# Layer 0 attention: one load queue at the start, first projections split by high and low weights

## The diff under test

- Loads: the context tiles and the identity matrix move from ScalarE's queue to SP's. The first key and value weights come as one load of 512 KB instead of two of 256 KB with the query weights between them. The order on SP is now: tokens, key and value weights of group 0, identity, both contexts, query weights of group 0, key and value weights of group 1, the two head gains, then the rest as before.
- First weights: the key half no longer has its own cast and difference; both halves are cast and subtracted in one instruction of 1,024 columns.
- ScalarE casts group 1's key and value weights ahead of the first key normalisation, and copies the first values ahead of the first query normalisation.
- TensorE: a key projection takes its two passes with high weights before it waits for the low weights. Query projections do the four high-weight passes and then the two low-weight ones; for the first two steps all high-weight passes come before all low-weight ones. The first value projection moves ahead of the first queries. Two more filler matmuls are issued, one ahead of the keys and one ahead of the queries.

```diff
-            if n == 0:
-                pe.wait_ge(s_k0h, 1)
-                pe.wait_ge(s_k0l, 1)
-            elif b == 0:
-                pe_W(pe, g, KV)
-            for m, (i, j) in enumerate(PASSES):
+            if b == 0:
+                pe.wait_ge(s_wh[KV], g + 1)
+            for m, (i, j) in enumerate(((0, 0), (1, 0), (0, 1))):
+                if m == 2 and b == 0:
+                    pe.wait_ge(s_wl[KV], g + 1)
...
+        def pe_FQ(pe, n, parts=(0, 1)):
             g, b = divmod(n, B)
+            if 0 in parts:
+                wait(pe, s_qn[0], before(n))
+                wait(pe, s_xl, B if n == 1 else b + 1)
+                if b == 0:
+                    pe.wait_ge(s_wh[Q], g + 1)
+                for k in range(KC):
+                    for x in (xh[b], xl[b]):
+                        nc.tensor.matmul(made(n, 0), x[:, k, :], c.wh[:, w_columns(g, Q, k)], start=k == 0 and x is xh[b], stop=False)
+            if 1 in parts:
+                if b == 0:
+                    pe.wait_ge(s_wl[Q], g + 1)
+                for k in range(KC):
+                    last = nc.tensor.matmul(made(n, 0), xh[b][:, k, :], c.wl[:, w_columns(g, Q, k)], start=False, stop=k == KC - 1)
+                last.then_inc(s_qk[0], 1)
...
-            if n == 0:
-                pe_W(pe, 0, KV)
...
-                (sem, dst, src), *gains = (first for first in c.first if first[0] is not c.s_identity)
-                sp.dma_start(dst, src).then_inc(sem, 16)
-                for i in range(2):
-                    at = KV * PW + i * W
-                    sp.dma_start(c.raw[:, first_keys(i)], c.dram["L0_attn"][:, at:at + W]).then_inc((s_k0, s_raw[0][KV])[i], 16)
-                    if i == 0:
+                for n, (sem, dst, src) in enumerate(c.first):
+                    if n == 1:
+                        load_w(0, KV)
+                    sp.dma_start(dst, src).then_inc(sem, 16)
+                    if n == 1:
+                        for b in range(B):
+                            sp.dma_start(cf[b][:], c.dram["ctxT"][b]).then_inc(s_ctx[b], 16)
                         load_w(0, Q)
-                load_w(1, KV)
-                for sem, dst, src in gains:
-                    sp.dma_start(dst, src).then_inc(sem, 16)
+                        load_w(1, KV)
...
-                c.pe_keep_clock(psY[:], 2)
+                c.pe_keep_clock(psY[:], 3)
                 pe_FK(pe, 0)
                 pe_FK(pe, 1)
+                pe_FV(pe, 0)
                 wait(pe, s_xl, B)
-                c.pe_keep_clock(spare, 6)
-                pe_FQ(pe, 0)
-                pe_FQ(pe, 1)
-                pe_FV(pe, 0)
+                c.pe_keep_clock(spare, 7)
+                for part in range(2):
+                    for n in range(B):
+                        pe_FQ(pe, n, (part,))
                 pe_FV(pe, 1)
...
-                dve_W0(dve, 0)
+                dve_W(dve, 0, KV)
                 for b in range(B):
                     dve_X(dve, b)
                 dve_F1(dve, 0, 1)
                 dve_W(dve, 0, Q)
-                dve_W0(dve, 1)
                 dve.wait_ge(c.s_first, c.n_first)
...
-                for sem, dst, src in c.first:
-                    if sem is c.s_identity:
-                        act.dma_start(dst, src).then_inc(sem, 16)
-                for b in range(B):
-                    act.dma_start(cf[b][:], c.dram["ctxT"][b]).then_inc(s_ctx[b], 16)
                 nc.scalar.preload_act_table_set("natural_log_exp_and_others")
-                act_W0(act, 0)
+                act_W(act, 0, KV)
                 for b in range(B):
                     act_A(act, b)
                 act_F(act, 0, 1)
                 act_W(act, 0, Q)
+                act_W(act, 1, KV)
                 act.wait_ge(s_nothing, 3)
                 act_R(act, 0, 1)
-                act_W0(act, 1)
                 act_F(act, 0, 0)
-                act_W(act, 1, KV)
+                act_V(act, 0)
                 act_R(act, 0, 0)
                 act_F(act, 1, 1)
                 act_F(act, 1, 0)
-                act_V(act, 0)
                 act_V(act, 1)
```

More of the change, by code:

```diff
@@ L501, in l0_attention @@
         s_ch, s_cl = S("context_high"), S("context_low")
-        s_k0 = S("first_key_weights_loaded")
-        s_k0h, s_k0l = S("first_key_weights_high"), S("first_key_weights_low")
         s_qk = [S("q_made"), S("k_made")]
@@ L559, in pool_W @@
             low_W(pool, nc.gpsimd, g, part)
[L561 to L576, removed]
         def pe_W(pe, g, part):
@@ L636, in pe_FK @@
             last.then_inc(s_qk[1], 1)
-        def pe_FQ(pe, n):
+        def pe_FQ(pe, n, parts=(0, 1)):
             g, b = divmod(n, B)
[L641 to L650, removed]
+            if 0 in parts:
[12 more added lines that the diff above has]
+                last.then_inc(s_qk[0], 1)
         def pe_FV(pe, n):
```

## The computation

```python
x = x + _L0_xattn_ref(_layernorm(x, axis=-1), ctx_1024, Wq, Wk, Wv, Wo, gq, gk)
...
def _L0_xattn_ref(hidden_states, encoder_hidden_states, Wq, Wk, Wv, Wo, gq, gk):
    q = (hidden_states @ Wq).reshape(B, Sq, H, D)
    k = (encoder_hidden_states @ Wk).reshape(B, Skv, H, D)
    v = (encoder_hidden_states @ Wv).reshape(B, Skv, H, D)
    q = rmsnorm(q, gq)
    k = rmsnorm(k, gk)
    scores = jnp.einsum('bqhd,bkhd->bhqk', q, k) * scale
    attn = jax.nn.softmax(scores, axis=-1)
    out = jnp.einsum('bhqk,bkhd->bqhd', attn, v)
    return out.reshape(B, Sq, H * D) @ Wo
```

## Where the time went without the edit

| | us |
|---|---|
| median of 3 runs (335.05 to 337.47) | 335.31 |
| the profiled execution | 336.4 |
| span of its slowest core | 334.6 |
| spans of the eight cores | 332.9 to 334.6 |

### Profiler output for the unedited kernel

The page is one execution under the profiler, slowest core; times in us unless marked ns, Lnnn a source line. Parts: engine busy times, 40 slices in busy tenths (PEclk is TensorE's granted clock), DMA queues, the critical chain, the costliest instruction groups (busy, mean ns, idle before and its releaser), DMA issues. The chain is left out here.

```text
span 334.6 us, 7040 instructions; the slowest of 8 cores (332.9 to 334.6 us)
## 1 busy us (share of the span) xinstructions
PE 301.5 (90%) x2407; PEld 243.4 (73%) x2423; DVE 238.0 (71%) x539; ACT 180.0 (54%) x437; POOL 177.7 (53%) x186
## 2 busy tenths in 40 slices
PE   7587799999999997988999999889989899899994
PEld 3356699998589864856899999547665566499993
DVE  4556677776477879675768874575778767579995
ACT  3257667775275557834576664134442356275640
POOL 1069933255136579933053797679724750106881
PEclk9799899999999999999999999999999999999999
DMA  7576820528200049006815200580000000172000
GB/s 159 210 230 180 215 69 2 167 118 248 44 1 2 1 106 319 18 1 190 266 52 217 66 1 2 164 262 2 2 1 2 0 2 2 58 228 96 0 2 31
DMA packets 12524, 31.25 MB, mean 93 GB/s; under 512 B 4165, under 2 KB 8009, under 8 KB 10570
## 3 DMA queue, kind: packets, MB, share of 16 engines
q1 hardware_dynamic: 11770, 29.17, 29.2%
q0 software_dynamic: 288, 1.44, 1.7%
q10 hardware_dynamic: 432, 0.20, 0.2%
HBM read 30.54 MB, written 0.26 MB: 92 GB/s over the span
## 5 line engine op out<-in xcount | busy, mean ns | idle before, releaser
L129 DVE TENSOR_TENSOR moe_wl<-moe_raw,moe_wh 128x768 fp32r<-128x768 f32 x35 | 34.9, 999 | 3.6 <-ACT moe_wh L121 3.6
L121 ACT CAST moe_wh<-moe_raw 128x768 fp32r<-128x768 f32 x45 | 37.2, 833 | 0.0
L1575 ACT ACTIVATE L_pT<-L_psE 128x1024 f32<-128x1024 f32 x20 | 20.5, 1024 | 25.4 <-PE L_psE L1539 25.4
L3199 POOL TENSOR_TENSOR L1moe_hl<-L1moe_hf,L1moe_hh 128x256 fp32r<-128x256 f32 x22 | 20.1, 923 | 25.2 <-ACT L1moe_hh L3239 22.5
L1554 DVE TENSOR_REDUCE L_mxp<-L_psS 128x8 f32<-128x1024 f32 (+2 forms) x24 | 24.7, 1042 | 7.7 <-PE L_psS L1525 7.5
L547 POOL TENSOR_TENSOR moe_wl<-moe_raw,moe_wh 128x1024 fp32r<-128x1024 f32 x9 | 22.5, 2502 | 14.0 <-ACT moe_wh L537 13.4
L129 POOL TENSOR_TENSOR moe_wl<-moe_raw,moe_wh 128x768 fp32r<-128x768 f32 x12 | 22.1, 1842 | 2.5 <-DVE L3moe_hl L2484 2.2
L537 POOL CAST moe_wh<-moe_raw 128x1024 fp32r<-128x1024 f32 x9 | 9.7, 1090 | 20.7 <-PE l_psY L727 20.7
L737 DVE TENSOR_REDUCE l_ss<-l_sq 128x4 f32<-128x512 f32 x16 | 10.4, 681 | 13.5 <-ACT l_sq L779 13.5
L3038 PE MATMUL L1moe_psGU<-L1in_xh,moe_wh 128*128 128x256 f32 x88 | 18.1, 287 | 0.8 <-issue 0.6
L3038 PE MATMUL L1moe_psGU<-L1in_xh,moe_wl 128*128 128x256 f32 x88 | 17.6, 281 | 0.0
(11 more groups left out here) (506 smaller groups left out, 1049.8 us busy)
## 6 DMA issues: line engine op xcount, KB each, us to landing
moe_raw<-in_L_pack SPq DMA_DIRECT2D x14, 1152.0 KB, 9.3
moe_raw<-in_L_attn SPq DMA_DIRECT2D x11, 512.0 KB, 7.1
moe_raw<-in_L_pack SPq DMA_DIRECT2D x2, 768.0 KB, 5.5
L1moe_spread<-in_c_gate_spread POOLq DMA_DIRECT2D x1, 1152.0 KB, 11.2
moe_raw<-in_L_attn SPq DMA_DIRECT2D x2, 256.0 KB, 6.3
moe_raw<-in_L_pack SPq DMA_DIRECT2D x1, 384.0 KB, 4.4
x<-in_x SPq DMA_DIRECT2D x1, 256.0 KB, 3.2
w_L1q<-in_L_xattn_Wq SPq DMA_DIRECT2D x1, 256.0 KB
```

What stands on the lines that cost most here:

```text
L121: copy(self.c.wh[:, s], self.c.raw[:, s]).then_inc(self.s_hi, 1)
L129: ops.tensor_tensor(self.c.wl[:, s], self.c.raw[:, s], self.c.wh[:, s].bitcast(F32), ALU.subtract).then_inc(self.s_lo, 1)
L1575: nc.scalar.activation(pT[m % 2][:], psE[:], ACT.Exp, scale=SCALE).then_inc(s_ex, 1)
L3199: nc.gpsimd.tensor_tensor(hl[u % SETS][:], hf[u % HF][:], hh[u % SETS][:].bitcast(F32), ALU.subtract).then_inc(s_hl, 1)
```

## Forecast, written ahead of the run

The prediction took a serial start, not an engine's throughput, to bound the kernel where the change acts. Its terms, -3.0 + 0.5 - 0.3 - 1.7 + 0.1 = -4.4 us, gave 330.9 us, range 329.3 to 333.4 us.

## Timing with the edit

New time over old: 0.9932, so faster.

The changed kernel takes 333.56 us (median of 10 runs, 332.14 to 335.08), the kernel before 335.58 us (median of 10, 334.69 to 337.47). The ratio is 0.9932, with an interval of 0.9904 to 0.9960: 2.0 us faster by the medians where 4.4 us were forecast. Every ratio here is one of mean times; by it the gain is 2.3 us. Two executions of the later comparisons, one of the kernel before (356.9 us) and one with identity and contexts put back (364.6 us), ran at a lower clock than the others and are left out of the spans and ratios.

What follows compares the result with a forecast made beforehand.

Steps and rivals of the forecast that it cites:

- Contexts land 3.0 us earlier: At VectorE's wait for the second context tile: in one queue it lands near 7.5 us, 3.0 us earlier.
- A difference of 1,024 columns costs 0.5 us more, as two of three passes start before it: VectorE's first weight difference, ahead of the first key projection: 1,024 columns add about 0.5 us; two of three passes start earlier.
- The clock may stay up, 0.3 us: TensorE's gap at the start shrinks, so the clock of 0.56 at 12 to 15 us may stay away: 0.3 us gained.
- Cast and value copy move ahead, 1.7 us: ScalarE's group 1 key-weight cast and first value copy move ahead; third keys and first transposes no longer queue: 1.7 us gained.
- The head gains may arrive late: Head gains, issued about 1 us later, may hold the first normalisation until 15.3 us, leaving a gain of about 1.2 us.
- One queue delivers the contexts only at 12 us: Strongest way to a slower kernel: identity and contexts land behind the weights, the chain starts 1.4 us later, time 336.7 us.
- Behind this start the work is the same, so the shift reaches the end: After the start: the work is unchanged and its weights come earlier, so the summed 4.4 us should reach the end.

## Looking back

### Why the prediction had the direction right and the size wrong

The forecast was 330.9 us, from 4.4 us of gain; 333.56 us were measured, 2.0 us of gain by the medians (2.3 us by the ratio of the means, 0.9932) and 0.16 us above the range of 329.3 to 333.4. The main cause of the measured gain is that the first loads land sooner and that the weights of the second head group are cast sooner. With the new load order alone, all engine orders as before, the kernel was at a ratio of 0.9953 to the kernel before (1.6 us faster). With the whole change but the cast put back in its old place it was at 0.9972, with the cast early at 0.9932, so the early cast is worth 1.3 us; the intervals overlap, but the median core moved by 1.3 us as well. The rest of the change (the first weights as one load with instructions of 1,024 columns, the order of the passes, the fillers) brought nothing more that the ratios show: with it and without the early cast the ratio was 0.9972, with the load order alone 0.9953.

The main cause of the shortfall is that the sum was one core's sum, and the cores came apart. The median core gained 3.8 us (333.4 to 329.6), the slowest, which is the metric, 2.6 us (334.4 to 331.8); up to 0.7 us of both may be the difference between two comparisons, in which the kernel before took 335.58 and 336.26 us, but the 1.2 us between them are not.

- **"Contexts land 3.0 us earlier."** This term was mis-sized. It was read from the slowest core of one execution, where the second context was cast at 10.56 us; the eight cores lay between 9.24 and 10.64 us, with a median of 9.85. And it set the landing at 7.5 us, when the 960 KB up to the end of the second context had come at 203 GB/s. What failed there is not the rate (210 GB/s from 6 to 9 us on the slowest core of the changed kernel) but the order: in one queue, bytes of the loads issued behind the contexts were moved before the contexts had landed. On the slowest core of the changed kernel VectorE waited for the second context until 9.54 us, and by then the DMA engines had moved 1.69 MB (9.54 us at a mean of 177 GB/s), where 0.98 MB (960 KB) would have been enough; they had moved that much by about 6.5 us (151 GB/s over the first 6.4 us). The median core cast the second context at 9.09 us in the changed kernel and at 8.34 us with the load order alone. Measured alone, the load order is worth 1.6 us, and that includes a clock that no longer falls.
- **"A difference of 1,024 columns costs 0.5 us more, as two of three passes start before it."** The cost is there: VectorE's instruction takes 1.22 us instead of 0.68. With the first key and value weights split again the ratio was 0.9901 against 0.9932, 1.0 us better, though the intervals overlap. The passes that start early do not hide it, since the third pass waits 1.49 us for the low weights on the slowest core.
- **"The clock may stay up, 0.3 us."** Right for six of eight cores, wrong for those that set the time. All cores before had a granted clock of 0.50 to 0.72 (0.50 is the 1.2 GHz level of 2.4 GHz) in the stretch 12 to 15 us; six now have 1.00, but core 7, after TensorE had idled 1.49 us, has 0.50 there and ends at 333.3 us. With five fillers in that gap all eight cores held 1.00 and the ratio was 0.9900. With the contexts back on the other queue all eight fell to 0.50 to 0.80, and the kernel was 1.6 us slower than before the change, where the contexts also landed 1.0 us later.
- **"Cast and value copy move ahead, 1.7 us."** The size held. From the first squares to the first transposes the median core took 10.02 us with the load order alone and 8.34 us with the whole change, 1.7 us less. But the copy had no part in it: with the copy early and the cast late the same way took 10.16 us.
- **"The head gains may arrive late."** They did, on three of the eight cores, where VectorE waited 0.73 to 1.14 us for a head gain (on the slowest core the second was issued at 6.64 us and not at 3.83, 2.8 us later and not 1 us). On the other five they were there in time. And their product, 0.15 us before, took up to 2.36 us, since it ran beside a GpSimd subtraction. It delayed the first key normalisation to 16.35 us in the median core (15.76 before). Neither cost anything, as the first transposes waited for TensorE's queue: from the first squares to the transposes the three cores that waited took 8.34 or 8.35 us, and so did the others, but for the two with the fallen clock.
- **"One queue delivers the contexts only at 12 us."** Not seen; the latest was 10.20 us.
- **"Behind this start the work is the same, so the shift reaches the end."** This step failed, in both directions. For the median core more than the shift arrived: it gained 2.9 us at the first scores and 4.2 us at the end, because 1.4 us came between the score maxima of steps 1 and 2 (a step is four heads of one sequence). There a VectorE product that takes 0.7 us undisturbed had taken 2.8 us on every core, behind a GpSimd subtraction; after the change it takes 0.85 to 2.06 us. On cores that hold the clock the way between the two maxima follows it: 9.46 us with the product at 2.79 us (before), 8.52 us at 2.06 us and 7.91 us at 1.24 us (changed), and 7.55 us at 0.88 us (with the cast put back). So the median core came near the forecast by luck, through two errors that cancel: 1.4 us too much for the loads, 1.4 us not foreseen. For the slowest core less arrived. Core 7 is 3.95 us behind the median core, and the timeline places all of it: 0.45 us by the first squares (late loads), 1.6 us more by the first transposes (the clock at 0.50), 1.0 us more by the maxima of step 0, behind a VectorE subtraction that took 3.37 us where it began just after one of GpSimd, and 0.9 us more by the maxima of step 1, where the product took 2.46 us.

The spread widened at the start because eight cores wait for loads that land at their own times. The first weight cast starts at 5.78 to 8.85 us on the eight cores with the 512 KB load of the change, and at 4.39 to 5.29 us with a 256 KB load of keys (the load order alone). As changed, the slowest core exceeds the median core by 2.3 us (1.1 before); with five fillers in TensorE's gap or with the split weights it is 1.7 us.

What makes a core the slowest differs from kernel to kernel, though. In the profiled execution of the changed kernel it was the clock at the start and two collisions with GpSimd, with 0.45 us from late loads. With the split weights it was the collisions, on a core whose loads came early. With the fillers, and with GpSimd's subtractions cut in four (margin 2.5 us, ratio 0.9930), it was a later fall of the clock: with the fillers two cores ran within 0.03 us of each other up to 31 us, then one had 0.60 and the other 1.00 in the stretch 36 to 39 us, and they ended 1.6 us apart. The kernel before has such a fall on six of its eight cores, the changed kernel on four. No run removed it, so how much of the margin is the start's and how much is this fall's stays open. Why the loads of one core land up to 3 us after another's stays open as well: no run here varied what the other cores load.

### What to carry to other kernels

When the metric is the slowest of several cores, read the wait to be removed, and the arrival that replaces it, on all cores; a term from the slowest core's page is one of the larger ones, and here the median core moved by 3.8 us and the slowest by 2.6. And count on later loads of the same queue to travel beside an early one: here 1.69 MB had been moved when a context landed that had 0.98 MB up to its end. Work placed between a late arrival and the critical result should be short at the low clock as well as at the high one: the change was a gain where the median core cast the second context at 9.1 us, and the same engine order a loss where it did so at 10.8 us. And when a change shifts an engine in time, look for instructions of unusual length before and after: a collision may dissolve or appear.

### What was not expected of the hardware

**VectorE waits for GpSimd.** A product with both inputs in SBUF (128x512) took 0.69 to 0.72 us alone, 2.79 us in the kernel before when it began 0.11 us behind a GpSimd subtraction of 2.36 us, and 1.06 us when the subtraction was cut in four. The kernel before, the first line of VectorE and the second of GpSimd:

```profile
38.96 2.79 DVE L766 TENSOR_TENSOR l_pn<-l_pr,l_rl 128x512 f32<-128x512 f32 x1
...
38.85 2.36 POOL L547 TENSOR_TENSOR moe_wl<-moe_raw,moe_wh 128x1024 fp32r<-128x1024 f32 x1
```

Even the product of two 128x1 columns was held for 2.32 us. A scaling of the same 128x512 size that reads PSUM was not: at 27.45 us on the changed kernel's core 7, inside a GpSimd subtraction, it took 0.67 us. The Trainium skill, SBUF — State Buffer, section "Who interferes with whom", states that a VectorE instruction with two SBUF inputs contends with a GpSimd instruction that reads SBUF and that the later one is blocked until the earlier ends; these rows agree.

**Two queues are not free.** With the contexts on ScalarE's queue, issued first there, the median core cast the second at 10.84 us; on SP's queue behind the 512 KB load it was 9.09 us. With the engine orders and the 256 KB loads of the kernel before it was 9.85 us on two queues and 8.34 us on one. The Trainium skill, DMA: Bandwidth & Descriptors, section "Issuing engines are not separate DMA queues", says that loads of different issuing engines run on the same 16 DMA engines and interleave; the later landing beside large loads fits that.
